# Attention heads: one query half after the other, softmax sums in the weighted values' banks, Wo slabs 2 and 3 used later

### Which function is being tuned?

```python
# x: (4, 2048, 2048), 16 heads of 128
def attn(x):                                  # x is layer-normed
    q, k, v = (split_heads(x @ W) for W in (Wq, Wk, Wv))
    scores = einsum('bthd,bshd->bhts', q, k) * tril(ones(T, T))   # masked scores are 0, not -inf
    a = softmax(scores / T ** 0.5, axis=-1)
    return merge_heads(einsum('bhts,bshd->bthd', a, v)) @ Wo

def ffn(x):                                   # x is layer-normed
    x1, x3 = split(quant(x) @ w13.T, 2)       # hidden 5632
    return quant(rmsnorm(relu(x1) ** 2 * x3)) @ w2.T

x = x + attn(layernorm(x))
x = x + ffn(layernorm(x))
```

### Which lines change?

- The 12 steps of a head are no longer alternating: four of half 0 come first, then eight of half 1.
- The Z tiles leave the fill queue. The two matmuls of the sums go to bank 4 or 5, behind the eviction of the weighted values there: half 0 behind the fill of step 7, half 1 behind that of step 1 of the next head. The reciprocal reads the bank itself; the count goes into the running sums instead.
- In half 1 GpSimd adds the second key block of each step into a sum of its own (csum2), VectorE the first; VectorE merges both at the end of the head. An exponential buffer is free when both are done.
- In the last head, the fill has tiles (row 0, slab 0) and (row 0, slab 1) of Wo; slabs 2 and 3 are issued behind step 4, not behind the sums of half 0 at the head's end. The first eight Wo tiles are taken in another order.

```diff
 STEPS = []
+for _i in range(4):
+    STEPS.append((_i, _i * 128, 512))
 for _i in range(NQB):
-    if _i < 4:
-        STEPS.append((_i, _i * 128, 512))
     STEPS.append((_i, max(512, _i * 128), TQ))
...
-        m.append(("O", 0, 0))
-    total = sum(UNITS[x[0]] for x in m)
-    for step, z in ((8, ("Z", _h, 0)), (2, ("Z", _h - 1, 1))):
...
+        m += [("O", 0, 0), ("O", 1, 0)]
...
+WO = [(0, 0), (0, 1), (1, 0), (1, 1), (0, 2), (0, 3), (1, 2), (1, 3)]
+WO += [(_t, _e) for _t in range(2, NQB) for _e in range(4)]
+WO_DONE = [1 + max(n for n in range(len(WO)) if WO[n][0] == _t) for _t in range(NQB)]
...
@@ gpsimd
+            g.wait_ge(a_exp, K + 1)
+            if lo >= 512:
+                done = acc_count(K, 1)
+                a = csum2[:, lo - 512:hi - 512]
+                if i == 0:
+                    g.wait_ge(v_mrg, h)
+                    g.tensor_copy(a, e[:, 512:512 + w]).then_inc(g_sum2, 1)
+                else:
+                    g.wait_ge(g_sum2, done)
+                    g.tensor_tensor(a, a, e[:, 512:512 + w], op=ADD).then_inc(g_sum2, 1)
+                return
...
-                g.tensor_tensor(a, e[:, 0:hi - lo], e[:, 512:512 + hi - lo], op=ADD).then_inc(g_sum, 2)
+                g.tensor_tensor(a, cnt[:], e[:, 0:w], op=ADD).then_inc(g_sum, 1)
...
-            for k in (0, 2, 4, 6):
+            for k in range(4):
                 column_sums(h, k)
             if h >= 1:
-                g.wait_ge(p_pj, INDEX[("Z", h - 1, 0)] + 1)
+                g.wait_ge(p_z, 2 * h - 1)
...
+            column_sums(h, 4)
             g.wait_ge(p_pj, last_index("K", h) + 1)
             if h + 2 < H:
                 g.dma_start(wqk[h % 2][:], wqk_d[h + 2]).then_inc(d_wqk[h % 2], 16)
-        g.dma_start(wo[2][:], wo_d[2]).then_inc(d_wo[2], 16)
-        g.dma_start(wo[3][:], wo_d[3]).then_inc(d_wo[3], 16)
+            elif h == H - 1:
+                g.dma_start(wo[2][:], wo_d[2]).then_inc(d_wo[2], 16)
+                g.dma_start(wo[3][:], wo_d[3]).then_inc(d_wo[3], 16)
+            for k in range(5, NS):
+                column_sums(h, k)
...
@@ tensor
+            t.wait_ge(v_pvu, 2 * h + half + 1)
+            t.matmul(bank(4 + half), onesb[:], zhi[half][:], start=True, stop=False)
+            t.matmul(bank(4 + half), onesb[:], zlo[half][:], start=False, stop=True).then_inc(p_z, 1)
...
+                if k == 1 and h >= 1:
+                    sums(h - 1, 1)
+                elif k == 7:
+                    sums(h, 0)
...
                 if i == 0 and h >= 1:
-                    t.wait_ge(v_pvu, 2 * h - 1 + half)
+                    t.wait_ge(v_z, 2 * h - 1 + half)
...
-        output(1, 0, DC - 1)
-        sums(H - 1, 1, bank(proj_bank(len(TILES) - 1)))
         output(2, 0, DC - 1)
+        sums(H - 1, 1)
         output(3, 0, DC - 1)
-        for tc in range(NQB):
-            for e in range(4):
-                output(4 * tc + e, DC - 1 if tc == 0 else 0, DC)
-            if 1 <= tc < NQB - 1:
+        for n, (tc, e) in enumerate(WO):
+            output(n, DC - 1 if n < 4 else 0, DC)
+            if 1 <= tc < NQB - 1 and n + 1 == WO_DONE[tc]:
                 transposes2(tc - 1)
...
@@ scalar: before the exponentials of step K
                     s.wait_ge(v_sum, acc_count(K - 2, 1))
+                    s.wait_ge(g_sum2, acc_count(K - 2, 1))
...
@@ vector
             if i == 0:
-                v.tensor_tensor(a, e[:, 0:hi - lo], e[:, 512:512 + hi - lo], op=ADD).then_inc(v_sum, 1)
+                v.tensor_scalar(a, e[:, 0:hi - lo], float(NB - 10), None, op0=ADD).then_inc(v_sum, 1)
+            elif i <= 4:
+                v.tensor_tensor(a, a, e[:, 0:hi - lo], op=ADD).then_inc(v_sum, 1)
             else:
-                v.tensor_tensor(a, a, e[:, 0:hi - lo], op=ADD)
-                v.drain()
-                v.tensor_tensor(a, a, e[:, 512:512 + hi - lo], op=ADD).then_inc(v_sum, 1)
+                v.scalar_tensor_tensor(a, e[:, 0:hi - lo], -2.0, a, op0=ADD, op1=ADD).then_inc(v_sum, 1)
...
+            v.wait_ge(g_sum2, acc_count(h * NS + NS, 1))
+            v.drain()
+            v.tensor_tensor(csum[1][:], csum[1][:], csum2[:], op=ADD).then_inc(v_mrg, 1)
...
-                if k == 0 and h >= 1:
+                if k == 0 and h >= 1:
                     head_pv(h - 1, 1)
-                    head_recip(0, 0)
+                elif k == 1 and h >= 1:
+                    head_recip(h - 1, 1, 0)
                 elif k == 2 and h >= 1:
-                    head_recip(0, 1)
-                    head_out(h - 1, 0)
-                elif k == 4 and h >= 1:
-                    head_recip(1, 0)
-                elif k == 6 and h >= 1:
-                    head_recip(1, 1)
+                    head_recip(h - 1, 1, 1)
+                elif k == 3 and h >= 1:
                     head_out(h - 1, 1)
-                elif k == 7:
+                elif k == 4:
                     head_pv(h, 0)
+                elif k == 8:
+                    head_recip(h, 0, 0)
+                elif k == 10:
+                    head_recip(h, 0, 1)
                 elif k == 11:
+                    head_out(h, 0)
                     high_low(h)
```

More of the change, by code:

```diff
@@ L47 @@
     PRE[_b] += {3: [("K", 0, 0), ("Q", 0, 0)], 7: [("Q", 0, 1)], 11: [("K", 0, 2)]}.get(_b, [])
-UNITS = {"V": 16, "K": 16, "Q": 16, "S": 14, "O": 15, "Z": 2}
+UNITS = {"V": 16, "K": 16, "Q": 16, "S": 14, "O": 15}
 FILL = NS - 1
@@ L51 @@
 for _h in range(H):
-    m = [("K", _h, 1), ("K", _h, 3)]
+    m = []
     if _h % 4 == 0:
         m.append(("S", _h // 4, 0))
+    m += [("K", _h, 1), ("K", _h, 3)]
     if _h < H - 1:
@@ L59 @@
     else:
-        m.append(("O", 0, 0))
-    total = sum(UNITS[x[0]] for x in m)
-    for step, z in ((8, ("Z", _h, 0)), (2, ("Z", _h - 1, 1))):
[L63 to L67, removed]
+        m += [("O", 0, 0), ("O", 1, 0)]
     MAIN.append(m)
-MAIN[H - 1].append(("Z", H - 1, 1))
 TILES = [x for seg in PRE for x in seg] + [x for m in MAIN for x in m]
 INDEX = {x: n for n, x in enumerate(TILES)}
-CLEARED = {x: 1 + sum(y[0] not in "ZO" for y in TILES[:n]) for n, x in enumerate(TILES)}
-def z_count(x):
-    return 2 * x[1] + x[2] + 1
+CLEARED = {x: 1 + sum(y[0] != "O" for y in TILES[:n]) for n, x in enumerate(TILES)}
+WO = [(0, 0), (0, 1), (1, 0), (1, 1), (0, 2), (0, 3), (1, 2), (1, 3)]
+WO += [(_t, _e) for _t in range(2, NQB) for _e in range(4)]
+WO_DONE = [1 + max(n for n in range(len(WO)) if WO[n][0] == _t) for _t in range(NQB)]
 def last_index(kind, a):
@@ L85, in last_cleared @@
     return CLEARED[TILES[last_index(kind, a)]]
-def proj_bank(n):
-    return 7 if n == len(TILES) - 1 else n % 2
 def wo_bank(n):
-    return (n % 4) ^ proj_bank(INDEX[("O", 0, 0)])
+    return (n % 4) ^ (INDEX[("O", 0, 0)] % 2)
 def fill_counts(h):
-    total = sum(UNITS[x[0]] for x in MAIN[h] if x != ("Z", H - 1, 1))
+    total = sum(UNITS[x[0]] for x in MAIN[h])
     if h < H - 1:
@@ L103, in fill_counts @@
     else:
-        own = 2 * UNITS["K"] + UNITS["Z"]
-        upto = [k * own // 6 for k in range(6)] + [own + k * (total - own) // 5 for k in range(6)]
+        own = 2 * UNITS["K"]
+        upto = [k * own // 3 for k in range(3)] + [own + k * (total - own) // 8 for k in range(9)]
     return [upto[k + 1] - upto[k] for k in range(FILL)] + [0]
@@ L162, in build_program @@
     ind = place("ind", 2560, 64, BF16)
-    cnt = place("cnt", 2688, 8, F32)
     epsc = place("epsc", 2720, 1, F32)
@@ L197, in build_program @@
     pvu = [place(f"pvu{i}", (176 + 2 * i) * KIB, 512, F32) for i in range(2)]
-    zs = [place(f"zs{i}", (180 + 2 * i) * KIB, 512, F32) for i in range(2)]
+    csum2 = place("csum2", 180 * KIB, 512, F32)
+    cnt = place("cnt", 182 * KIB, 512, F32)
     rz = [place(f"rz{i}", (184 + 2 * i) * KIB, 512, F32) for i in range(2)]
@@ L258, in build_program @@
     g_sum = sem("g_sum")
+    g_sum2 = sem("g_sum2")
     g_sumh = sem("g_sumh")
@@ L279, in build_program @@
     v_sum = sem("v_sum")
+    v_mrg = sem("v_mrg")
     v_hl = sem("v_hl")
@@ L302, in build_program @@
     p_pv = sem("p_pv")
+    p_z = sem("p_z")
     p_wo = sem("p_wo")
@@ L354, in sync_program @@
         for tc in range(NQB):
-            sy.wait_ge(v_wo, 4 * tc + 4)
+            sy.wait_ge(v_wo, WO_DONE[tc])
             sy.dma_start(x1sp_d[tc * 128:(tc + 1) * 128, :], x1s[tc % 3][:]).then_inc(d_sp[tc % 3], 16)
@@ L398, in column_sums @@
             K = h * NS + k
+            w = hi - lo
+            e = eb[K % 3]
+            g.wait_ge(a_exp, K + 1)
[9 more added lines that the diff above has]
+                return
             done = acc_count(K, 0)
-            e = eb[K % 3]
             a = csum[0][:, lo:hi]
-            g.wait_ge(a_exp, K + 1)
             if i == 0:
                 g.wait_ge(g_hl, h)
-                g.tensor_tensor(a, e[:, 0:hi - lo], e[:, 512:512 + hi - lo], op=ADD).then_inc(g_sum, 2)
+                g.tensor_tensor(a, cnt[:], e[:, 0:w], op=ADD).then_inc(g_sum, 1)
             else:
                 g.wait_ge(g_sum, 2 * done)
```

(115 more changed lines are left out.)

### What does the profiler show before the change?

The page is one execution under the profiler, slowest core; times in us unless marked ns, Lnnn a source line. Parts: engine busy times, 40 slices in busy tenths (PEclk is TensorE's granted clock), DMA queues, the critical chain, the costliest instruction groups (busy, mean ns, idle before and its releaser), DMA issues.

```text
span 1882.6 us, 25547 instructions; the slowest of 8 cores (1850.2 to 1882.6 us)
## 1 busy us (share of the span) xinstructions
PE 1795.2 (95%) x8756; PEld 828.0 (44%) x8756; DVE 849.9 (45%) x1365; ACT 411.2 (22%) x596; POOL 280.0 (15%) x324
## 2 busy tenths in 40 slices
PE   3999999999999999959999999999999998999999
PEld 2444444444444444424444444444444443444444
DVE  4542455555555567757742222222222249581011
ACT  2442233333333334413321111111111110000000
POOL 0001111111112122210012222222222211000000
PEclk9788899999999999989999999999999999999999
DMA  9523111311221135094344344365443417569321
GB/s 224 161 79 57 23 23 23 68 23 23 38 52 23 23 62 87 10 187 153 130 91 86 71 75 82 69 119 99 78 79 70 88 23 145 113 136 165 98 90 45
DMA packets 27483, 154.98 MB, mean 82 GB/s; under 512 B 3296, under 2 KB 3552, under 8 KB 12768
## 3 DMA queue, kind: packets, MB, share of 16 engines
q0 software_dynamic: 12672, 102.80, 31.6%
q1 hardware_dynamic: 14688, 50.56, 7.7%
HBM read 239.36 MB, written 16.78 MB: 136 GB/s over the span
## 4 chain that ended last, share of the span: by engine, by line
PE 89%; DMA 5%; ACT 2%; DVE 2%; issue 1%; DVEq 1%; POOL 0%; SPq 0%; ACTq 0%; POOLq 0%
PE PS L708 32%; PE PS L516 18%; PE PS L741 15%; PE PS L505 12%; PE PS L661 5%; PE PS L630 3%; DMA xin<-xt 2%; DMA wo<-wo 2%; PE PS L603 2%; PE PS L605 1%; DMA w2s<-w 1%; PE PS L569 1%; PE PS L646 0%; ACT kf L765 0%; ACT eb L802 0%
## 5 line engine op out<-in xcount | busy, mean ns | idle before, releaser
L708 PE MATMUL PS<-xqfm,slab 128*128 128x512 bf16 x2816 | 608.6, 379 | 0.0
L708 PEld LDWEIGHTS PS<-xqfm,slab 128*128 128x128 bf16 x2816 | 275.4, 98 | 331.9 <-issue 0.7
L516 PE MATMUL PS<-lnx,wqk 128*128 128x512 bf16 x1536 | 365.3, 388 | 7.1 <-ACT kf L765 5.6
L741 PE MATMUL PS<-w2s,arena 128*128 128x512 bf16 x1408 | 307.4, 381 | 6.8 <-DMA w2s<-w 6.6
L505 PE MATMUL PS<-wv_sb,lnx 128*128 128x512 bf16 x1024 | 249.1, 396 | 4.8 <-ACT vt L763 4.8
L1044 DVE TENSOR_TENSOR ut<-PS,rt 128x512 f32<-128x512 f32 x88 | 60.9, 692 | 409.6 <-PE PS L708 409.6
L516 PEld LDWEIGHTS PS<-lnx,wqk 128*128 128x128 bf16 x1536 | 150.8, 99 | 189.3 <-issue 48.2
L741 PEld LDWEIGHTS PS<-w2s,arena 128*128 128x128 bf16 x1408 | 138.4, 98 | 175.5 <-issue 11.8
L454 POOL TENSOR_TENSOR sqacc<-sqacc,sq 128x512 f32<-128x512 f32 x86 | 108.7, 1264 | 464.6 <-ACT sq L824 464.6
L802 ACT ACTIVATE eb<-PS 128x1024 bf16<-128x1024 f32 (+1 forms) x192 | 153.5, 806 | 31.4 <-DVE PS L954 17.6
L831 ACT ACTIVATE rt<-PS 128x512 f32<-128x512 f32 x88 | 52.5, 597 | 493.3 <-PE PS L708 493.3
(11 more groups left out here) (112 smaller groups left out, 1174.2 us busy)
## 6 DMA issues: line engine op xcount, KB each, us to landing
slab<-w POOLq DMA_DIRECT2D x44, 1024.0 KB, 9.2
w2s<-w POOLq DMA_DIRECT2D x16, 1408.0 KB, 20.8
wqk<-wqk POOLq DMA_DIRECT2D x16, 1024.0 KB, 9.4
xin<-xt SPq DMA_DIRECT2D x15, 1024.0 KB, 9.1
wo<-wo POOLq DMA_DIRECT2D x4, 2048.0 KB, 20.4
x1s<-xt SPq DMA_DIRECT2D x8, 1024.0 KB, 5.0
x1sp<-x1s SPq DMA_DIRECT2D x8, 1024.0 KB, 4.3
ot<-x1sp SPq DMA_DIRECT2D x32, 256.0 KB, 5.5
```

The lines of the kernel that those rows point to most:

```text
L516: ins = t.matmul(bank(pb), wqk[a % 2][:, w0 + c * 128:w0 + c * 128 + 128], lnx[:, c * T + b * 512:c * T + b * 512 + 512], start=(c == 0), ...
L708: ins = t.matmul(bank(b0 + x), slab[fb % 4][:, x * D + c * 128:x * D + c * 128 + 128], xqfm[:, c * TQ + hf * 512:c * TQ + hf * 512 + 512], ...
L741: ins = t.matmul(bank(b), arena[:, f * TQ + hf * 512 + j * 128:f * TQ + hf * 512 + j * 128 + 128], w2s[slot][:, (f % 11) * 512:(f % 11) * ...
```

### How fast was the old version?

| | before |
| --- | --- |
| measured time, median of 3 | 1868.09 us (1867.81 to 2061.44) |
| the profiled execution's own time | 1884.17 us, span 1882.6 us on core 2 (cores: 1850.2 to 1882.6 us) |
| busy: TensorE matmul / VectorE / ScalarE / GpSimd | 1795.2 / 849.9 / 411.2 / 280.0 us (95 / 45 / 22 / 15%) |
| granted TensorE clock, mean of the cores | 0.976 to 0.994 |
| chain that ended last | TensorE 89%, DMA 5%, ScalarE 2%, VectorE 2% |

### Faster or slower?

The edit saved 0.87% of the run time.

The changed kernel took 1852.57 us (median of four, 1850.28 to 2123.88) beside 1868.06 us before: 0.9913 of the time, 95% interval 0.9894 to 0.9933; the medians differ by 15.5 us. In some executions of every kernel here the cores of one die show a lower granted clock and the time is longer, as in the longest of these four; the ratios leave those executions out. The profiled execution took 1850.28 us, with spans of 1838.0 to 1848.7 us and granted clocks of 0.989 to 0.993 on the eight cores.

What follows compares the result with a forecast made beforehand. The prediction took TensorE, busy for 95% of the span, to bound the head loop. It summed 1868 - 9 - 11 + 3 = 1851 us, with perhaps 2 more from the last head: 1849 us, range 1840 to 1862.

Steps and rivals of the forecast that it cites:

- its size, 9 us: Heads: with the sums in banks 4 and 5, nearly all waits for kf and vt go, about 9 us.
- VectorE and GpSimd have room: Heads: both engines can take the work the change gives them; no time counted for it.
- The step to Wo: After the heads: slabs 2 and 3 issued 5 us earlier, two tiles in front (7 us); about 11 of 14.8 us back.
- The penalty: Row 0 of Wo: only two tiles before its transposes, where it had four; 3 us more waiting.
- The rival: GpSimd's added sums hold up exponentials, 1.5 us in each of 16 heads, slabs no earlier: 1875 us; no separate chance given.
- -2 for the last head: Last head: less waiting there may give 2 us more.

### Why was the prediction right, and where its sizes were off?

- **The main cause is the bank that the sums left.** The prediction had the two matmuls of the softmax sums in the queue of projections as the reason for a wait each: the next projection needs the bank of the one before them, whose eviction has had only two matmuls of time. That mechanism held. In heads 0 to 14 the 24 waits for evicted projections (12.4 us) went to none, and that stretch fell from 636.0 to 625.5 us. With the sums of 14 heads put back into that queue and all else as changed, 22 such waits came back and the heads rose from 650.2 to 662.2 us or more: the whole gain of the heads, 11 of the 15.5 us.
- **That its size, 9 us, came near the 10.5 us is in part luck.** The prediction counted 17 waits with 8.9 us of idling; in heads 0 to 14 there were 24 with 12.4 us. And a wait costs more than the idle time beside it. In the kernel before, on core 1:

```profile
727.59 0.38 PE L558 MATMUL PS<-zhi,onesb 128*128 128x512 bf16 x1
727.80 0.38 PE L559 MATMUL PS<-zlo,onesb 128*128 128x512 bf16 x1
728.69 1.46 PE L516 MATMUL PS<-lnx,wqk 128*128 128x512 bf16 x6 [0.51 <-ACT qf L767]
```

  The starts are 0.21 us apart in the stream and 0.89 us across the wait, so it costs 0.67 us, not 0.51 us: the 0.16 us by which a product of 0.38 us outlasts its slot are no longer covered by the next. By the distances of their starts the 24 waits cost 16.4 us. The page "TensorE: Matmul & The Clock Gate" of the Trainium skill says in its Part 2 that the drain of a matmul is overlapped by the one behind it; these rows agree, and show the price when there is none behind it. (The ends of products are modelled in the profile, so the starts decide.)

  Against the 16.4 us stand costs that the prediction put at nothing: three new waits for VectorE's eviction of the weighted values (4.7 us by the same measure), 0.6 us more at the exponentials, and 1.9 us of products that stood ahead of the first product of weights and values (PV) before and follow it now. Gaps of about 0.1 us, 1.6 us in all, went as well. Taken together, what TensorE loses between starts in heads 0 to 14 fell from 28.1 to 15.7 us; 12.4 us less, with 1.9 us more work, are the 10.5 us.
- **"VectorE and GpSimd have room" held.** With both key blocks given back to VectorE it was busy 46 us longer in the heads, and they took 650.5 us all the same. One exception, the three new waits of 4.2 us, is the subject of the last section.
- **The step to Wo was oversized.** The prediction expected 11 of the 14.6 us of waits for Wo's slabs 2 and 3 back, by an issue 5 us earlier and by two tiles of the second row put in front of them (7 us). 7.7 us of waiting stayed, so 6.9 came back. The slabs were issued 10.3 us before the end of the heads instead of 8.0, only 2.3 us earlier, and flew 31.9 instead of 31.3 us, so slab 3 landed 1.7 us earlier against that end. GpSimd sets the issue: from 760.45 to 768.8 us it works without much of a pause through the sums of half 0, their split and step 4, while the last K projection, which had to read the slabs' place, was done at 763.4 us. With the slabs issued 11.5 us later, slab 3 landed 7.3 us later and the step was 7 us longer, so the landing does set it. And of the two tiles put in front, one stands in the last head, not behind it. There it came free: that head took 24.9 us with 15 more products (3.2 us), 25.5 us before, since TensorE's idle time in it fell from 5.8 to 2.6 us. With the tiles taken row by row again the step took 134.2 us, between the 136.4 us before and the 132.0 us after. So the new order is worth 2.2 us net, which leaves 2.2 us to the earlier issue and the tile in the last head.
- **The penalty was forecast as 3 us and was 4.** The wait of the first transposes rose from 1.97 to 6.04 us, because only two tiles stand between the end of row 0 and its transposes. With the rows in the old order it was 1.97 us again. The eviction added 0.8 us (1.28 us for x1s, the residual rows, 0.47 us before).
- **The rival did not come.** GpSimd was to hold up the exponentials by 1.5 us in each of 16 heads. It does hold up ScalarE, which it did not before, in heads 0 to 14 of core 1 (us in total, times, longest):

```profile
ACT eb L807 <- POOL csum L415: 5.9, 8, 0.8
ACT eb L807 <- POOL csum L404: 3.7, 3, 1.5
```

  But hardly any of these 9.6 us reaches TensorE, which has projections to do meanwhile: its waits for exponentials within the stretch rose only from 7.3 to 7.8 us.
- The sum: forecast -9 for the heads, -11 + 3 for the step, -2 for the last head, -19 in all; measured -10.5, -4.4 and -0.6, -15.5 in all. The terms that were mis-sized are the step to Wo, by 3.6 us, and the last head, by 1.4 us, whose waiting did fall but was filled with the tile of Wo.

### What carries over to other kernels?

A short tile in a rotation of two banks made the next long one wait for an eviction that it would otherwise not have seen, some 0.5 us each in 22 to 24 places here: look for waits right behind the shortest tiles, and give those another bank. Price such a wait by the distance of starts across it, not by its idle time alone. When tiles are brought forward to cover a transfer, see which chain of another engine they had covered where they stood.

### What was not expected of the hardware?

The three new waits, in which the softmax sums wait for VectorE to evict the weighted values (pvu), come from what VectorE does before that. At the end of a head it splits its sum of the exponentials into a high and a low part in bf16 (zhi, zlo) while GpSimd begins the sums of the next head. In the changed kernel, core 1, VectorE's rows of the heads (busy us, mean ns):

```profile
L925 DVE TENSOR_TENSOR zlo<-csum,zhi 128x512 bf16<-128x512 f32 x15 | 22.3, 1487 | 1.1
L923 DVE CAST zhi<-csum 128x512 bf16<-128x512 f32 x15 | 18.1, 1205 | 1.4
```

Before, the same two took 746 (one of 1498 ns among them) and 427 ns, and at the end of the last head of the changed kernel, where GpSimd has nothing left to add, 690 and 430 ns. One of the 15 heads, with both engines:

```profile
723.96 1.50 POOL L410 TENSOR_TENSOR csum<-cnt,eb 128x512 f32<-128x512 f32 x1 [1.23 <-ACT eb L807]
724.53 1.20 DVE L923 CAST zhi<-csum 128x512 bf16<-128x512 f32 x1
725.59 1.15 POOL L415 TENSOR_TENSOR csum<-csum,eb 128x512 f32<-128x512 f32 x1
725.81 1.49 DVE L925 TENSOR_TENSOR zlo<-csum,zhi 128x512 bf16<-128x512 f32 x1
```

With both key blocks given back to VectorE they still took 1485 and 1298 ns, since GpSimd's two additions of the first step of half 0 meet them as in the changed kernel: that is why the waits for pvu stayed. In the changed kernel each is about 0.75 us longer than before, 1.5 us together, and in heads 12 to 14, which last 32 to 34 us where those before them last 42 to 47 us, the sums wait for it.

The kernel before shows, for the subtraction, that what counts is which engine begins first. In 14 of its first 15 heads the subtraction began before GpSimd's addition and took about 0.69 us; in one it began after it and took 1.50 us, with the addition the shorter instead. One head of each kind:

```profile
767.03 0.69 DVE L916 TENSOR_TENSOR zlo<-csum,zhi 128x512 bf16<-128x512 f32 x1
767.17 1.56 POOL L405 TENSOR_TENSOR csum<-eb 128x512 f32<-128x512 bf16 x1 [12.76 <-ACT eb L802]
...
444.46 1.14 POOL L405 TENSOR_TENSOR csum<-eb 128x512 f32<-128x512 bf16 x1 [19.05 <-ACT eb L802]
444.65 1.50 DVE L916 TENSOR_TENSOR zlo<-csum,zhi 128x512 bf16<-128x512 f32 x1
```

The page "SBUF — State Buffer" of the Trainium skill, section "Who interferes with whom", says that VectorE's casts in a two-port mode, and its instructions with two inputs in SBUF against a GpSimd instruction that reads SBUF, block against GpSimd. The slower subtraction agrees, and so does the slower cast if it ran in such a mode, which no row tells. That the blocking is the cause was read from the overlap in the traces; no run kept GpSimd idle there.
